# Masking the even heads on ScalarE, with the staging of a later tile put ahead of the first sigmoid

### Which function is being tuned?

```python
scores = jnp.where(causal_mask, -jnp.inf, scores) + decay
attn = jax.nn.softmax(scores, axis=-1)
out = jnp.einsum('bhij,bhjd->bhid', attn, V)
out = out.transpose(0, 2, 1, 3).reshape(B, T, D)
x = x + out @ Wo.T + bo
...
shared_out = _swiglu(fx @ w_shared_in) @ w_shared_out
probs = jax.nn.softmax(fx @ w_gate + gate_bias, axis=-1)   # top 2 of 8
hid = _swiglu(fx @ w1_shared)
routed_out += wdense[:, e:e + 1] * (hid @ w2[e])           # for each expert
```

### Which lines change?

`heads_even` moves from VectorE (tensor_scalar) to ScalarE (a Copy activation with the mask as per-partition scale). It waits for `both_ready` of the tile before, since `even2` is read there by another engine. On ScalarE it stands right before `heads_hi`. The staging of tile s + 2 moves from behind the second sigmoid to behind the exponentials, ahead of the first sigmoid. The same move of `heads_even` is made for tile 0 in the stage before.

```diff
-        def heads_even(dve, u):
-            wait(dve, "pv_done", u + 1)
-            nc.vector.tensor_scalar(even2[:], heads[:, :, 0, :], pair_mask[:, 0:1], None, ALU.mult).then_inc(F["even_ready"], 1)
+        def heads_even(act, u):
+            wait(act, "pv_done", u + 1)
+            wait(act, "both_ready", u)
+            nc.scalar.activation(even2[:], heads[:, :, 0, :], ACT.Copy, scale=pair_mask[:, 0:1]).then_inc(F["even_ready"], 1)
...
                     evacuate(NB - 1, range(1))
+                    heads_even(act, 0)
                     heads_hi(act, 0)
...
                     over_blocks(dve, step)
-                    heads_even(dve, 0)
                     heads_both(dve, 0)
...
                         if attends(s):
                             exponentials(act, u)
+                        if prepares(s):
+                            stage(act, s + 2, par)
                         if hides(s):
                             wait(act, "l_done", s * 2 + 1)
...
                             nc.scalar.activation(th[:, 1, :], pb[:, 5, 0:HID], ACT.Tanh, scale=0.5).then_inc(F["th_done"], 1)
-                        if prepares(s):
-                            stage(act, s + 2, par)
                         if attends(s):
+                            heads_even(act, u)
                             heads_hi(act, u)
...
                             hidden(s, 1)
-                        if attends(s):
-                            heads_even(dve, u)
                         if hides(s):
```

### What did one profiled run look like?

One profiled execution on the slowest core, in us unless ns is written; L12 is line 12 of the kernel. 1 busy time (PEld: TensorE's weight loads), 2 busy tenths in 40 slices (PEclk: granted clock), 3 DMA queues, 4 the chain that ended last, 5 costly groups with the idle time before them and its releaser, 6 DMA issues. The chain is left out here.

```text
span 646.1 us, 23455 instructions
## 1 busy us (share of the span) xinstructions
PE 599.3 (93%) x9051; PEld 516.4 (80%) x9051; DVE 518.7 (80%) x1576; ACT 420.8 (65%) x1144; POOL 283.7 (44%) x581
## 2 busy tenths in 40 slices
PE   4979999999999999999985899879999999999996
PEld 3769999999999999899975788757777777777774
DVE  5746888888888888888885876479999999999973
ACT  4738988888898889888882655335545455445432
POOL 4314535454543454454434341224555565555523
PEclk9999999999999999999995899879999999999999
DMA  8422122212211221121000000000000000000000
GB/s 232 147 74 49 46 53 59 57 44 56 59 48 41 60 59 49 48 60 48 19 8 18 2 1 2 1 2 10 10 10 10 10 18 11 9 11 9 11 18 16
DMA packets 46635, 24.09 MB, mean 37 GB/s; under 512 B 20860, under 2 KB 46016, under 8 KB 46528
## 3 DMA queue, kind: packets, MB, share of 16 engines
q1 hardware_dynamic: 46464, 22.62, 13.2%
q0 software_dynamic: 64, 0.00, 0.0%
HBM read 20.51 MB, written 2.10 MB: 35 GB/s over the span
## 5 line engine op out<-in xcount | busy, mean ns | idle before, releaser
L729 ACT ACTIVATE PR<-SC,neg_max 128x257 f32<-128x257 f32 x256 | 128.3, 511 | 0.0
L769 DVE TENSOR_SCALAR_CACHE_REDUCE SC<-pb 128x257 f32<-128x257 f32 x256 | 98.1, 421 | 24.6 <-PE pb L863 24.4
L863 PE MATMUL pb<-KR,QB 64*128 64x258 f32 x768 | 81.9, 303 | 0.6 <-PEq L307 0.5
L660 POOL COPY PL<-PR 128x4 f32<-128x4 f32 x64 | 12.4, 193 | 155.7 <-ACT PR L729 155.7
L775 DVE COPY PTs<-pb 128x512 f32<-128x512 f32 x64 | 44.3, 692 | 28.6 <-PE pb L876 28.2
L876 PE MATMUL pb<-ident,PR 64*128 64x64 f32 x1024 | 58.1, 228 | 4.0 <-ACT PTs L736 1.4
L863 PEld LDWEIGHTS pb<-KR,QB 64*128 64x128 f32 x768 | 60.6, 189 | 1.1 <-issue 1.0
L1536 ACT ACTIVATE weighted<-pb,gw 128x256 f32<-128x256 f32 x64 | 26.8, 472 | 51.9 <-PE pb L965 51.9
L233 PE MATMUL pb<-KVh,TR 64*128 64x256 f32 x512 | 57.2, 293 | 0.0
L965 PE MATMUL pb<-W2h,HTh 128*128 128x512 f32 x128 | 55.2, 431 | 0.3 <-ACT weighted L1536 0.2
L170 ACT ACTIVATE KR<-pb,bk 128x512 fp32r<-128x512 f32 x64 | 40.6, 686 | 18.5 <-PE pb L223 18.5
(11 more groups left out here) (247 smaller groups left out, 1886.7 us busy)
## 6 DMA issues: line engine op xcount, KB each, us to landing
CXl<-in_ctx_dram SPq DMA_DIRECT2D x64, 128.0 KB, 2.7
CXh<-in_ctx_dram SPq DMA_DIRECT2D x64, 64.0 KB, 2.8
X<-in_x_dram SPq DMA_DIRECT2D x4, 512.0 KB, 4.4
OT<-in_L_ffn_w_dram SPq DMA_DIRECT2D x16, 128.0 KB, 2.1
out_dram<-X SPq DMA_DIRECT2D x16, 128.0 KB, 1.7
QT<-n_L_ffn_w_shared_in_dram SPq DMA_DIRECT2D x1, 512.0 KB, 7.1
QT<-in_L_ffn_w_shared_dram SPq DMA_DIRECT2D x1, 512.0 KB, 7.2
wqraw<-in_L_xattn_Wq_dram SPq DMA_DIRECT2D x1, 256.0 KB, 4.2
```

What stands on the lines that cost most here:

```text
L729: nc.scalar.activation(PR[k][:, g, :], SC[k][:, g, :], ACT.Exp, bias=neg_max[k][:, g:g + 1], scale=-1.0, accum_out=sums[par][:, g, k:k + 1 ...
L769: nc.vector.tensor_scalar(SC[k][:, g, :], psS[r][:, 0:S], -CLAMP, CLAMP, ALU.max, ALU.min, accum_out=neg_max[k][:, g:g + 1]).then_inc(clip ...
L863: last = nc.tensor.matmul(psS[h][:, 0:SP_], q, KR[k][ROWS[h], c, kb, x, :], start=m == 0, stop=m == 2)
```

### How fast was the old version?

| | before |
|---|---|
| median of 3 runs | 647.09 us (646.69 to 648.39) |
| the profiled execution | 647.86 us, span 646.1 us |
| PE busy | 599.3 us, 93% |
| VectorE (DVE) busy | 518.7 us, 80% |
| ScalarE (ACT) busy | 420.8 us, 65% |
| GpSimd (POOL) busy | 283.7 us, 44% |
| granted TensorE clock, mean | 0.975 |
| ScalarE, scaled copy PSUM to SBUF, 128x256 (L1536) | x64, mean 472 ns |

### Did it help?

The edit hardly moved the run time (-0.27%).

| | before | after |
|---|---|---|
| first median | 647.09 us | |
| median over 22 runs of each | 648.15 us | 646.27 us |
| ratio | | 0.9973 (95%: 0.9963 to 0.9982) |
| a second comparison: median, ratio | 648.07 us | 646.64 us, 0.9989 (0.9972 to 1.0006) |
| the profiled execution | 647.86 us, span 646.1 us | 644.92 us, span 643.2 us |

The change makes the kernel 1.75 us faster (0.0027 x 648.15; 1.2 to 2.4 us), where 2.8 us was forecast. The second comparison, with 12 runs of the changed kernel, gives 0.7 us and doesn't exclude zero. The two profiled executions alone differ by 2.9 us, which is more than the medians do: a pair of traces shows where time went, and not how much of it stays in the median.

What follows compares the result with a forecast made beforehand. The prediction took a loop through VectorE, TensorE and GpSimd, about 13.8 us per tile, to bound the last stage; 14 to 15 tiles at 0.19 us took 2.8 us off 647.1 us, giving 644.3 us, range 642.6 to 646.6.

Steps and rivals of the forecast that it cites:

- The staging of queries and values fits into ScalarE's gap ahead of the first sigmoid: Last stage, ScalarE: staging of 0.41 plus 1.68 us fits a gap of 2.6 us per tile, so should delay nothing.
- ScalarE is free when the value matmuls end: Last stage: ScalarE can start the even heads' mask once the value matmuls end, as a scaled copy of 0.47 us.
- The second mask, that of the odd heads, starts 0.29 us earlier: VectorE, last stage: with handoffs and copy it starts at 505.99, 0.29 us earlier instead of 0.48; gate operations and split follow.
- TensorE lets the projection start at most 0.19 us earlier: Last stage, output projection: the matmul started at 507.80 leaves TensorE free at 508.03, capping the projection's move at 0.19 us.
- its wait of 0.26 us before the residual: VectorE, last stage: it idles about 0.26 us before the residual, so it can follow the earlier projection.
- 14 to 15 tiles gain, and nothing stands against them: Sum over the last stage: 14 to 15 tiles at 0.19 us give 2.8 us off 647.1 us.
- a costlier handoff between the engines: TensorE to ScalarE to VectorE costs 0.5 us more per tile: 650 us; chance of slower by over 0.3%: 0.08.
- The milder miss: Another wait further round the last stage's loop eats the gain: 646 to 647 us; chance of within 0.3%: 0.22.

### Why the gain was there, and smaller than forecast

**The main cause.** In the profiled executions the kernel gained 0.20 us in each of the steady steps of the last stage: 13.80 us before, 13.60 after, at the full granted clock in both. The mask of the even heads left VectorE, and ScalarE did it beside VectorE's work. Twelve steps and the tail behind them make 13 x 0.20 = 2.6 us. Two losses stood against it. Tile 0, whose attention is computed in the stage before, lost 0.65 us, and one step of the last stage lost 0.57 us. The sum of the three is 1.4 us; measured were 1.75 us (1.2 to 2.4, ratio 0.9973) and, in a second comparison, 0.7 us (ratio 0.9989, 0.9972 to 1.0006). With tile 0's mask put back on VectorE the kernel was 2.8 us faster than before (0.9957, 0.9941 to 0.9972), which is what the forecast had for the whole change. In that kernel's trace both losses are gone: tile 0 takes 7.21 us again from the transpose of its probabilities to its residual, and the long step takes 13.61 us. So its 2.8 us (1.8 to 3.8) go with the 2.6 us of the last stage alone.

**The staging of queries and values fits into ScalarE's gap ahead of the first sigmoid: right, and it is what makes the change possible.** ScalarE's wait there fell from 39.2 to 13.8 us in the last stage. Alone, the move changed nothing (0.9997, 0.9981 to 1.0012). Without it, the mask on ScalarE stands behind 2.1 us of staging, the second mask starts 0.84 us later than before, a step takes 14.90 us and the kernel was 2.5% slower (1.0247).

**ScalarE is free when the value matmuls end: right in the last stage.** In the tile looked at, the mask started at 503.90, 0.06 us after those matmuls ended at 503.84, and took 0.48 us. Left out altogether it gave a step of 13.59 us against 13.60, so on ScalarE it costs the step nothing.

**The second mask, that of the odd heads, starts 0.29 us earlier: 0.20 measured, and this is a mis-sized term.** The forecast assumed that what follows on VectorE keeps its length. The gate's 128x8 product (`gprob`) moved up into the slot of the mask and grew from 0.22 to 0.41 us. GpSimd is adding a row to X there, from 503.79 to 504.53, and the product ends with it, at 504.55; before, it started at 506.15, when that addition had just ended (505.40 + 0.73 = 506.13). The Trainium skill, SBUF — State Buffer, section "Who interferes with whom", says that VectorE and GpSimd share a port pair, that a `tensor_scalar` can take it in some of its modes, and that the one that comes second is blocked for the other's whole instruction; the ends at 504.55 and 504.53 in this trace agree with it. In the last tile of the same trace no GpSimd row runs beside the product: it took 0.22 us, and the second mask started at 613.78, 2.45 us after the turn (the transpose of the probabilities) instead of 2.50. So 0.05 us of the missing 0.09 are the longer product, and the rest are hundredths in the handoffs and in the length of the copy.

**TensorE lets the projection start at most 0.19 us earlier: right for the start, though in the steady steps VectorE comes just as late.** After the change the last matmul ahead of the projection starts at 506.17, and 0.23 us later TensorE is free: 506.40, exactly when the projection starts. But the low part of the split, which the projection needs, also ends there, at 505.74 + 0.61 = 506.35. Two kernels were meant to part the two, one with the first mask left out, one with the second mask put ahead of the gate's product as well. In their steady steps the low part still started 3.77 and 3.79 us after the turn, as with the change (3.77), so VectorE and TensorE stayed tied. Only the last tile of the kernel without the first mask parts them: the low part was ready 4.19 us after the turn, and the projection's first matmul still started at 4.43. The residual behind it came at 5.34 us instead of 5.45, so for the residual the limit lies 0.11 us further, as far as this one tile shows. The forecast also let VectorE follow without its wait of 0.26 us before the residual: that wait is gone in the trace after, and the residual starts 0.21 us earlier, 5.45 for 5.66 us.

**14 to 15 tiles gain, and nothing stands against them: wrong, and this is the step that failed.** The sum counted tiles of the last stage and put the first tile, whose mask moves too in the stage before, at nothing, without a row of that stage. There ScalarE reaches the mask only behind the evacuation of a query block, which waits 2.72 us for TensorE, while on VectorE the mask could be done at once. From the turn of the probabilities to the residual tile 0 took 7.87 us instead of 7.22. Thirteen tiles gained the 0.20 us from that turn to the second mask; in the two at the start of the last stage, where the granted clock was lower in part, the residual came 0.23 and 0.07 us earlier. In a kernel that has nothing but this part of the change, the same 7.88 us stand in the trace, and it was 0.23% slower (1.0007 to 1.0039), 1.5 us. That is more than 0.65 us, and 8 of its 12 executions had a mean granted clock of 0.973 or less, against 3 of 29 of the kernel before beside it; the other four took as long as the kernel before at such a clock (648.04 and 647.95 us). So the loss of 0.65 us is shown inside the tile, and its share of the kernel's time is not.

**One step lost 0.57 us, which no row of before could tell.** In both traces of the changed kernel, and at the same instruction, VectorE starts its index search 0.60 us after the maximum instead of 0.26. Late by that, the tiny product behind it (`gw`) meets GpSimd's addition and takes 0.72 us for 0.16. The kernel with the mask on ScalarE and the staging left in place has the same gap in the same step, 0.62 us; its VectorE program is the same, instruction for instruction. Where VectorE's program differs there is none of that size: 0.26 us with tile 0's mask back on VectorE, and 0.45 us in the kernel with the mask left out and the second mask moved up. The cause is not shown; that VectorE waited for its instructions is a guess.

**The other side, a costlier handoff between the engines: it didn't come.** From the end of the value matmuls to ScalarE's start it was 0.06 us. The milder miss, another wait round the loop that would leave 646 to 647 us, is where the median of 646.27 us fell, but by luck: the steady steps kept their whole 0.20 us, and the losses came elsewhere.

**What the granted clock leaves open.** The kernel with the mask left out was 3.3 us faster than before (2.3 to 4.4), and the terms in its trace add up to 2.0 us. Between the turn of the second tile and the start of the steady steps the granted clock was below full speed in every trace, and the distance from that turn to the next follows it: 15.06 to 15.80 us at a mean clock of 0.83, 16.83 to 17.03 at 0.74 (the kernel before), and 18.91 at 0.62. Over whole executions the same shows: the changed kernel had the lower clock (0.973 or less) in 13 of 34 executions and the kernel before in 9 of the 56 for which it is known, and such executions took some 2 us longer. Among the others the changed kernel was 1.6 us faster than the kernel beside it in the second comparison (646.32 and 647.95 us), where all executions together give 0.7. Whether the change itself shifts the clock is not shown. Medians that differ by under 1 us can't be put down to a line of the program here.

### What carries over to other kernels?

When work moves to another engine, look at every place where it is called, the first and the last tile too: in each, ask what stands ahead of it in the new engine's own order and what that waits for. Freeing a slot on VectorE moves the next instructions into it, so look at what GpSimd does in those tenths of a microsecond; a tiny product that just cleared GpSimd's addition can come to stand under it. A gap on an engine is best filled with work that has no late input, which then makes room at the moment when the critical result arrives.

### What was not expected of the hardware?

- The same 128x8 operations on VectorE had two lengths, by whether a GpSimd addition or product ran beside them: `gprob` 0.22 and 0.41 us, `gw` 0.16 and 0.72 us. With two inputs in SBUF, as `gw` has them, the Trainium skill, SBUF — State Buffer, section "Who interferes with whom", names contention with a GpSimd instruction that reads SBUF; the common end of both (517.14 and 517.11 us in the kernel with the staging left behind) agrees.
- Moving the critical chain by 0.84 us lengthened the step by 1.10 us, since the shift changed which small operations met GpSimd.
- VectorE stalled for about 0.34 us at one instruction, in the same step in three traces with the same VectorE program (two of the changed kernel, one with the staging left behind), and not in a kernel that differs from it by a single VectorE instruction in the stage before.
- TensorE's granted clock near the start of the last stage differed between kernels whose work there is almost the same: 0.74 before, 0.83 with the change, 0.62 with tile 0's mask alone on ScalarE. At its lowest it was 0.50, the 1.2 GHz of 2.4. In the trace before, TensorE was busy 0.32 us of the 2 us from 422 us on and 1.26 us of the next two, in which the clock fell (0.87); from 426 to 432 us it stood at 0.50.
